# The first layer of a vision tower: loops written out, a new order on all engines, and the column term of the distances as two bfloat16 products

## The diff under test

All groups are written out; `body(g)` runs for g from -2 to 8 on every engine, and a step whose group does not exist is left out. The pixel steps run further ahead: the first three turns and two products of group g+2 stand in the body of group g. The ring's uses follow a list (`turns`), and the second norm's transposes of group g stand at the end of body g between the rows of group g+1. The columns' term is no longer made from squares: GpSimd splits minus half of the squared norm, which VectorE holds per row, into three parts that bfloat16 holds exactly; 48 such columns (four images) are turned by one more transpose, and two bfloat16 products an image with a 0/1 mask add them up for both halves of rows.

```diff
-        sqT = l.sb("xnT_sq", [D, GI, SP])
+        part = l.sb("neg_half_sq_parts", [TP, 2, 2, 3, HG])
+        cols = l.sb("neg_half_sq_rows", [NROW, 2, TP], BF16)
+        which = l.sb("image_mask", [NROW, 2, HG, TP], BF16)
...
+        turns = (("turn", 0, 0), ("turn", 1, 0), ("dots", 0, 0), ("dots", 1, 0), ("turn", 2, 0), ("dots", 2, 0), ("dots", 3, 0), ("turn", 3, 0),
+                 ("mix", 0, 0), ("dots", 4, 0), ("dots", 5, 0), ("dots", 6, 0), ("mix", 1, 0), ("dots", 7, 0), ("mix", 2, 0), ("mix", 3, 0),
+                 ("rows", 0, 1), ("rows", 1, 1), ("rows", 2, 1), ("scores", 0, 0), ("rows", 3, 1), ("scores", 1, 0), ("scores", 2, 0), ("scores", 3, 0))
...
+                def three_parts(g, h):
...
+                    pool.wait_ge(sqr, 4 * g + 2 * h + 2)
+                    nc.gpsimd.tensor_tensor(round16[:, 0, :, :], src, zeros, ALU.add).then_inc(partr, 1)
+                    pool.wait_ge(partr, done + 1)
+                    nc.gpsimd.tensor_tensor(rest[:, :, :], src, round16[:, 0, :, :], ALU.subtract).then_inc(partr, 1)
+                    pool.wait_ge(partr, done + 2)
+                    nc.gpsimd.tensor_tensor(round16[:, 1, :, :], rest[:, :, :], zeros, ALU.add).then_inc(partr, 1)
...
+                    nc.gpsimd.tensor_tensor(part[:, h, :, 2, :], across(rest[:, :, :]), across(round16[:, 1, :, :]), ALU.subtract).then_inc(partr, 1)
...
+                    rstds(g, 0, True)
+                    rstds(g, 1, True)
+                    three_parts(g, 0)
+                    rstds(g, 2, True)
+                    rstds(g, 3, True)
+                    three_parts(g, 1)
...
-                        nc.tensor.matmul(o, xnT[:, b, q * TP:(q + 1) * TP], xnT[:, b, :], start=True, stop=False)
-                        x = nc.tensor.matmul(o, nhalf[:, :], sqT[:, b, :], start=False, stop=True)
+                        nc.tensor.matmul(o[:, q, :], xnT[:, b, q * TP:(q + 1) * TP], xnT[:, b, :], start=q == 0, stop=False, skip_group_check=True)
+                    for i in range(2):
+                        x = nc.tensor.matmul(o[:, :, i * TP:(i + 1) * TP], which[:, i, b % HG, :], cols[:, b // HG, :].unsqueeze(1).broadcast_to([NROW, 2, TP]), start=False, stop=i == 1, skip_group_check=True)
...
+                    turn0(g, 0)
+                    logits(g - 1)
+                    T(g + 1, 3)
+                    co_turn(0)
+                    turn0(g, 1)
+                    M(g + 1, 2)
+                    co_layer(0)
                     dots(g, 0)
+                    T(g + 1, 4)
...
+                    tokens_rows(g + 1, 2)
+                    scores(g, 0)
+                    tokens_rows(g + 1, 3)
+                    T(g + 2, 2)
+                    scores(g, 1)
+                    scores(g, 2)
+                    M(g + 2, 1)
+                    scores(g, 3)
...
-                    nc.scalar.copy(o, slot(f"turn{k}")[:, 0:2 * SP])
-                    nc.scalar.activation(sqT[:, 2 * k:2 * k + 2, :].rearrange("p i n -> p (i n)"), slot(f"turn{k}")[:, 0:2 * SP], ACT.Square).then_inc(xtr, 1)
+                    x = nc.scalar.copy(xnT[:, 2 * k:2 * k + 2, :].rearrange("p i n -> p (i n)"), slot("turn", g, k)[:, 0:2 * SP])
+                    if k % 2:
+                        x = nc.scalar.copy(cols[:, k // 2, :], slot("turn", g, k)[0:NROW, 2 * SP:2 * SP + TP])
+                    x.then_inc(xtr, 1)
```

More of the change, by code:

```diff
@@ L248, in _ @@
                 nc.vector.memset(co["apad"][:, :, :], 0.0)
+HG = GI // 2
+NROW = 6 * HG
 def embed_and_attend(nc, m, t, keep, pixels, co, front):
@@ L314, in slot @@
[L314 to L327, removed]
@@ new lines, in embed_and_attend, with slot, take @@
+        uses = [(n, g + o, k) for g in range(-1, NG) for n, k, o in turns if 0 <= g + o < NG]
+        place = {use: i for i, use in enumerate(uses)}
+        reader = {"rows": (hrd, 4), "scores": (xn1tr, 4), "turn": (xtr, 4), "dots": (ds_r, 8), "mix": (h1r, 4)}
+        def slot(n, g, k):
+            return ring[place[n, g, k] % 3]
+        def take(pe, n, g, k):
+            if place[n, g, k] >= 3:
+                stage, of, j = uses[place[n, g, k] - 3]
+                sem, count = reader[stage]
+                pe.wait_ge(sem, count * of + j + 1)
@@ L338, in embed_and_attend, with filled, here @@
+        def filled(eng, n, g, k):
+            eng.wait_ge(full, place[n, g, k] + 1)
+        def here(g):
+            return 0 <= g < NG
         with nc.Block() as block:
@@ L349, in store @@
                     sp.dma_start(t["xn1"][bass.ds(g * GI, GI)].rearrange("b (t p) d -> p b t d", p=TP), xn1[:, :, :, :]).then_inc(stored, 16)
[L351 to L361, removed]
-                        sp.wait_ge(cutr, JP * g + JP)
[L363 to L366, removed]
+                for g in range(NG + 1):
+                    if g + 2 < NG:
+                        sp.wait_ge(cutr, JP * g + JP)
+                        load_pixels(sp, t, pixels, g + 2, g % 2)
+                    if g == 1:
+                        sp.wait_ge(co["steps"], COEF_STEPS * 4 + 2)
+                        sp.dma_start(t["apad"].rearrange("(a p) n -> p a n", p=D), co["apad"][:, :, :]).then_inc(co["stored"], 16)
+                    if g:
+                        store(g - 1)
                 sp.wait_ge(stored, 32 * NG + 32)
@@ L371, in _ @@
             def _(pool):
-                nc.gpsimd.memset(nhalf[:, :], -0.5).then_inc(cst, 1)
+                nc.gpsimd.memset(whichf[:, :, :, :], 0.0).then_inc(pgo, 1)
+                for i in range(6):
+                    pool.wait_ge(pgo, 1 + i)
+                    nc.gpsimd.affine_select(out=whichf[:, i // 3, :, :], in_=whichf[:, i // 3, :, :], compare_op=ALU.not_equal, fill=1.0,
+                                            base=-HG * i, pattern=[[-1, HG], [0, TP]], channel_multiplier=1).then_inc(pgo, 1)
+                pool.wait_ge(pgo, 7)
+                nc.gpsimd.tensor_copy(which[:, :, :, :], whichf[:, :, :, :]).then_inc(cst, 1)
                 nc.gpsimd.memset(h0T[:, :, SP - 1:SP], 0.0).then_inc(cst, 1)
@@ L404, in _ @@
[L404 to L408, removed]
+                def three_parts(g, h):
+                    across = lambda x: x.rearrange("p b q -> p q b")
+                    zeros = zerot[:, 0:2].unsqueeze(1).broadcast_to([TP, HG, 2])
+                    done = 12 * g + 6 * h
+                    src = nhsq[:, HG * h:HG * h + HG, :]
+                    pool.wait_ge(sqr, 4 * g + 2 * h + 2)
[4 more added lines that the diff above has]
+                    nc.gpsimd.tensor_tensor(round16[:, 1, :, :], rest[:, :, :], zeros, ALU.add).then_inc(partr, 1)
+                    if g:
+                        pool.wait_ge(xtr, 4 * g - 2 + 2 * h)
+                    nc.gpsimd.tensor_tensor(part[:, h, :, 0, :], across(round16[:, 0, :, :]), across(zeros), ALU.add).then_inc(partr, 1)
+                    pool.wait_ge(partr, done + 3)
+                    nc.gpsimd.tensor_tensor(part[:, h, :, 1, :], across(round16[:, 1, :, :]), across(zeros), ALU.add).then_inc(partr, 1)
+                    nc.gpsimd.tensor_tensor(part[:, h, :, 2, :], across(rest[:, :, :]), across(round16[:, 1, :, :]), ALU.subtract).then_inc(partr, 1)
@@ new lines, in _ @@
+                coefficient_root(nc, pool, co, 0)
+                for g in range(NG):
+                    rstds(g, 0, True)
[4 more added lines that the diff above has]
+                    three_parts(g, 1)
+                    if g == 0:
+                        coefficient_root(nc, pool, co, 1)
+                    rstds(g, 0, False)
+                    if g == 0:
+                        coefficient_root(nc, pool, co, 2)
+                    rstds(g, 1, False)
+                    if g == 0:
+                        coefficient_root(nc, pool, co, 3)
+                    rstds(g, 2, False)
+                    rstds(g, 3, False)
@@ L412, in T @@
                 def T(g, jp):
+                    if not here(g):
+                        return
                     u = JP * g + jp
                     pe.wait_ge(cutr, u + 1)
-                    if not (isinstance(g, int) and u == 0):
+                    if u:
                         pe.wait_ge(evAC, u * 2)
@@ L429, in M @@
                     pe.wait_ge(evB, u + 1)
-                    if not (isinstance(g, int) and u == 0):
+                    if u:
                         pe.wait_ge(evO, u)
                     for c, n in enumerate(CH):
-                        x = nc.tensor.matmul(pO[:, 0:2 * ROWS], wT[0:n * PX, c, :], xT[0:n * PX, jp % 2, c, :], start=c == 0, stop=c == len(CH) - 1)
+                        x = nc.tensor.matmul(pO[:, 0:2 * ROWS], wT[0:n * PX, c, :], xT[0:n * PX, u % 2, c, :], start=c == 0, stop=c == len(CH) - 1)
                     x.then_inc(tokM, 1)
                 def tokens_rows(g, k):
-                    take(pe, g, f"rows{k}")
+                    if not here(g):
+                        return
+                    take(pe, "rows", g, k)
                     if k == 0:
```

(230 more changed lines are left out.)

271 lines of the change are left out of this document (76 added, 195 removed).

## The program it belongs to

```python
tokens = einsum('bsd,hd->bsh', patches, W) + b            # 196 patches of 588 pixels, 128 features
h = concatenate([cls, tokens], axis=1) + pos              # 197 rows an image
x = layernorm(h)
sq = sum(x * x, axis=-1)
dist2 = maximum(sq[:, :, None] + sq[:, None, :] - 2 * einsum('bse,bte->bst', x, x), 0)
attn = softmax(exp(-dist2), axis=-1)
h = h + einsum('bst,bte->bse', attn, x)
x1 = layernorm(h)
S = softmax(x1 @ Wg, axis=-1)                             # router of the first feed-forward
...                                                       # experts, a Toeplitz mixer, a second feed-forward
```

## Where the time went without the edit

| | |
|---|---|
| median of 3 runs | 1553.43 us (1553.28 to 1559.17) |
| profiled execution | 1551.86 us, span 1550.1 us, granted clock 0.946 |
| TensorE matmul / weight load busy | 1376.5 us / 1193.2 us |
| VectorE / ScalarE / GpSimd busy | 1023.7 / 884.2 / 540.1 us |
| `M` products (L433), busy in all | 134.2 us |

### Profiler output for the unedited kernel

One profiled execution on the slowest core, in us unless ns is written; L12 is line 12 of the kernel. 1 busy time (PEld: TensorE's weight loads), 2 busy tenths in 40 slices (PEclk: granted clock), 3 DMA queues, 4 the chain that ended last, 5 costly groups with the idle time before them and its releaser, 6 DMA issues. The chain is left out here.

```text
span 1550.1 us, 30419 instructions
## 1 busy us (share of the span) xinstructions
PE 1376.5 (89%) x9020; PEld 1193.2 (77%) x9020; DVE 1023.7 (66%) x3935; ACT 884.2 (57%) x2030; POOL 540.1 (35%) x581
## 2 busy tenths in 40 slices
PE   2799989989984799898999589997999999999998
PEld 2698889889884576665666467775999999999997
DVE  0576665666666877879777567223777777777776
ACT  2467766756753477786777779212444444444443
POOL 0111220221123155343454400003555555565553
PEclk9999999989976899999999889998999999999999
DMA  5304321431114514232332343672111111111110
GB/s 173 142 1 146 132 74 71 137 107 43 30 43 119 171 54 117 86 98 55 111 96 63 88 137 115 188 242 68 37 41 46 41 35 46 46 33 43 46 36 15
DMA packets 171403, 130.69 MB, mean 84 GB/s; under 512 B 10325, under 2 KB 166276, under 8 KB 168628
## 3 DMA queue, kind: packets, MB, share of 16 engines
q1 hardware_dynamic: 171316, 129.70, 27.9%
HBM read 96.87 MB, written 32.81 MB: 84 GB/s over the span
## 5 line engine op out<-in xcount | busy, mean ns | idle before, releaser
L1848 PE MATMUL ps_f<-f_xnT_parts,l_wide 128*128 128x384 f32 x891 | 180.1, 346 | 1.6 <-DVE f_h L2074 1.6
L1836 POOL TENSOR_TENSOR f_lexp<-f_consts,f_lsub 128x24 f32<-128x24 f32 x33 | 137.8, 4175 | 90.6 <-DVE f_lsub L2024 90.6
L1848 PEld LDWEIGHTS ps_f<-f_xnT_parts,l_wide 128*128 128x128 f32 x891 | 151.3, 188 | 1.8 <-issue 1.8
L433 PE MATMUL ps_tokens<-pixelsT,patch_wT 112*128 112x224 f32 (+1 forms) x560 | 134.2, 393 | 10.0 <-ACT pixelsT L565 6.1
L1051 POOL TENSOR_TENSOR expert_rows_parts<-expert_rows,expert_rows_parts 98x512 fp32r<-98x512 f32 x64 | 82.7, 1293 | 165.1 <-ACT expert_rows_parts L1243 164.7
L433 PEld LDWEIGHTS ps_tokens<-pixelsT,patch_wT 112*128 112x128 f32 (+1 forms) x560 | 114.9, 212 | 15.2 <-ACT pixelsT L565 7.8
L1934 ACT ACTIVATE f_gate<-ps_f 128x384 f32<-128x384 f32 x132 | 65.0, 492 | 104.5 <-PE ps_f L1848 103.3
L386 POOL TENSOR_TENSOR ln_var_eps<-ln_meanvar,ln_eps 99x4 f32<-99x4 f32 x64 | 13.2, 207 | 296.1 <-DVE ln_meanvar L721 294.9
L1858 PE MATMUL ps_f<-l_down,f_hidden 128*128 128x128 f32 x792 | 110.2, 283 | 0.1
L1091 PE MATMUL ps_e_hidden<-expert_in,e_w 128*128 128x392 f32 x256 | 99.1, 517 | 0.7 <-DVE expert_in L1361 0.7
L1858 PEld LDWEIGHTS ps_f<-l_down,f_hidden 128*128 128x128 f32 x792 | 96.0, 192 | 4.2 <-DVE f_hidden L2064 0.3
(11 more groups left out here) (212 smaller groups left out, 3521.1 us busy)
## 6 DMA issues: line engine op xcount, KB each, us to landing
pixels<-in_x SPq DMA_DIRECT2D x24, 1200.5 KB
toeplitz<-scratch_apad SPq DMA_DIRECT2D x128, 153.1 KB
wanted_tokens<-scratch_slots SPq DMA_DIRECT2D x16, 606.4 KB
scratch_h<-front_rows SPq DMA_DIRECT2D x8, 792.0 KB
scratch_xn<-xn SPq DMA_DIRECT2D x8, 792.0 KB
xn_rows<-scratch_xn SPq DMA_DIRECT2D x8, 792.0 KB
h_rows<-scratch_h SPq DMA_DIRECT2D x8, 792.0 KB
front_rows<-scratch_xs SPq DMA_DIRECT2D x16, 396.0 KB
```

The costliest lines, as they stand in the source:

```text
L433: x = nc.tensor.matmul(pO[:, 0:2 * ROWS], wT[0:n * PX, c, :], xT[0:n * PX, jp % 2, c, :], start=c == 0, stop=c == len(CH) - 1)
L1836: nc.gpsimd.tensor_tensor(lexp[:, :, :].rearrange("p j e -> p (j e)"), cons[:, 2, :], lsub[:, :, :].rearrange("p j e -> p (j e)"), ALU.pow ...
L1848: x = nc.tensor.matmul(psum(s)[:, 0:COL], w["wide"][:, a, c], xnp[:, b, :], start=p == 0, stop=p == 2)
```

## Measured

New time over old: 0.9725, so faster.

| | before | after |
|---|---|---|
| median | 1553.36 us | 1513.65 us (4 runs, 1503.5 to 1517.2) |
| ratio | | 0.9725, 95% interval 0.9683 to 0.9767 |
| profiled execution, span | 1551.86 us, 1550.1 us | 1515.97 us, 1514.1 us |

A forecast was written before the change was run, and what follows sets the result against it. TensorE was taken to bound the kernel; column term and boundary savings bring a group from 57.5 to about 48.5 us, 63 us over seven groups, plus a few in the prologue: 1489 us, range 1462 to 1522 us.

The forecast's parts named there:

- less work on ScalarE: In the groups: the squares, 16.8 us in all, leave ScalarE; off the bound, but frees the engine that TensorE waits for.
- the three savings: Per group: cheaper column products 2.5 to 3.8 us, boundary idle and lost clock 4 to 7 us, squares off ScalarE.
- The order's part: At the group's boundary: spread xn1 transposes and no loop end give back half to three quarters, 4 to 7 us a group.
- The first failed step: In the distances: sixteen bfloat16 products replace float32 ones of 5.3 us, two more transposes 0.2 us; net 2.5 to 3.8 us a group.
- The few microseconds of the prologue: Before the groups: the prologue with its pixel steps interleaved gives a few us beyond the 63 us of seven groups.
- The second failed step: In the last group: the sum counted 63 us over seven groups and gave no term for a lower clock there.
- The third failed step: In the groups before the change: three pairs of 115 us each, 57.5 us a group, falling to about 48.5 us.
- The named way to be slower: Between norm and distances, twice a group: GpSimd's six dependent operations stall TensorE 10 us a group, giving 1570 us; slower 0.04.

## Review

### Why the prediction was right, and where it was wrong

It forecast 1489 us within 1462 to 1522, from a cheaper column term, a better order on TensorE and less work on ScalarE, and the kernel took 1513.65 us, 2.8% less than before. Faster was right, and so was TensorE as the engine that sets the time; the size was not: 40 us came where 64 were forecast. That the time lies in the range owes something to luck: one of the three savings was enough to bring it there.

**The main cause of the gain is the new order.** The new order with the old float32 column term took 1505.1 us, no more than the full change, against 1552.2 us for the kernel before. Writing the loops out in the old order gave 1543.2 us, 9 us less; the order then gives the other 38 us. What the parts of the order give singly (pixel steps further ahead, the list of the ring's uses, the second norm's transposes between the rows) was not measured. The old order with loops written out and the new column term took 1574.5 us, 31 us more than with the old term.

**The order's part was forecast rightly.** It said that a wait of 3.1 us for ScalarE's copy, one of 1.9 us on issue, and a low clock behind them would give back 4 to 7 us a group. With the float32 term and the loops written out, a group falls from 50.99 us at a clock of 0.97 in the old order to 45.56 us at 1.00 in the new, 5.4 us, and one with a larger fall of the clock from 54.3 to 47.2 us; against the kernel before, with its loops, the six groups came down from 53.1 to 46.2 us each. TensorE's idle in a group went from 3.66 to 0.24 us. The few microseconds of the prologue came too: 4.6 us.

**The first failed step is the column term**: sixteen bfloat16 products in place of sixteen float32 ones were to save 2.5 to 3.8 us a group. At the full clock they save 1.46 us (45.56 to 44.10). The group without any term takes 40.20 us, so the new term costs 3.9 us where 1.4 to 2.7 and 0.2 for two transposes were put down. The timeline shows it, first without the term, then with it (four records of an image's distances, then the two bfloat16 products):

```profile
133.58 0.83 PE L473 MATMUL ps_ring<-xnT 128*99 128x198 f32 x4
134.25 2.06 PE L430 MATMUL ps_tokens<-pixelsT,patch_wT 126*128 126x224 f32 x10
```

```profile
130.74 0.84 PE L508 MATMUL ps_ring<-xnT 128*99 128x198 f32 x4
131.50 0.37 PE L510 MATMUL ps_ring<-neg_half_sq_rows,image_mask 24*99 24x198 bf16 x2
131.81 0.56 PE L487 MATMUL ps_ring<-ident,xn 99*128 99x99 f32 x4
```

The pair of bfloat16 products takes 0.31 us up to the next product, 0.15 us each, and it starts 0.76 us behind the distances' start and not 0.67; the row of its weight loads shows a wait on issue:

```profile
131.50 0.16 PEld L510 LDWEIGHTS ps_ring<-neg_half_sq_rows,image_mask 24*99 24x99 bf16 x2 [0.26 <-issue]
```

That is 0.40 us an image, 3.2 us a group; the rest of the 3.9, 0.7 us, was not taken apart; the two transposes lie in it. The two loads, of 24 rows and 99 columns, take 0.08 us each. The Trainium skill, in "TensorE: Matmul & The Clock Gate", section "LDWEIGHTS (loading the stationary operand)", says that a load's time goes by its columns and not by its rows, by its figure an estimate of 0.08 us for 99 columns; this trace agrees with the figure.

**The second failed step is the clock in the last group**, which the sum left out. That group has no pixel steps, before and after. It took 44.7 us against 36.8 before, with TensorE's idle nearly the same (7.5 and 7.0 us) and its granted clock at 0.58 against 0.78, between 1.2 and 2.4 GHz and mostly at the lower. The same order with the float32 term had 37.6 us at 0.73. With 5.3 us of useless float32 products added to that group alone it took 40.5 us at 0.81; the kernel took 1503.2 us, but of the 12.7 us between the two profiled spans only 4.2 lie in that group, and 10.4 behind it, in unchanged code. Why the clock stays low with the bfloat16 term is open. Too little work is not the reason by itself: the same order without any column term has less work still, and its last group took 33.9 us at 0.80. And in the changed kernel's last group TensorE was busy without a pause for 18.7 us at half clock:

```profile
401.69:420.42 18.73, 18.73 (x65) 13.07 (x65) 8.43 (x33) 8.17 (x31) 2.65 (x10) 0.50 0.00 0
```

The same page of the Trainium skill, section "What's actually happening", says that the low clock is the default and activity releases it. The group with the added products agrees; in the stretch above the clock stayed at half although TensorE was busy throughout, and there the measurement decides.

What the cheaper term saves in the other groups, about 6 us over the five full ones, was so lost again.

**The third failed step is the period before.** The sum started from 57.5 us a group, from stretches of 115 us that were taken for pairs of groups, though nothing in them marked a group's start. The router's products, one block a group, lie 318.4 us apart over six groups, 53.1 us each. So the fall to 45.3 us was 7.7 us a group and not 9, though the forecast level of 48.5 us was itself too high: ScalarE and VectorE were put near 38 us and thought to stop the gain, and took 34.5 us. That ScalarE no longer makes the squares was said to free the engine that TensorE waits for; with the squares back in the new order TensorE's idle in a full group was the same 0.24 us, so this brought nothing.

**The named way to be slower** was GpSimd's chain of six operations, stalling TensorE 10 us a group. In the new order TensorE has no wait on it in the full groups. In the old order the new term did make the kernel slower, but that wait was 0.3 us in a full group; the granted clock, 0.87 where the better groups had 0.97, took 5.6 us a group. What the prediction put at nothing is the making of the 0/1 mask on GpSimd at the start: the first pixel transpose waits 7.6 us for GpSimd's constants and starts at 33.9 us, against 29.1 us in the same order with the old term; 1.5 of these 4.8 us are left at the first router block.

### What to carry to other kernels

Measure a repeating stage from one instruction of a pass to the same one of the next, not from a window of round length. Price a small product by what TensorE's timeline gains when it is absent: 24 rows of bfloat16 took nearly three quarters of the time of the full float32 product that they replaced. Where TensorE has idle stretches, a cheaper form of its work can come back as a lower clock: the bfloat16 term did so in the old order (0.97 to 0.87 in a group) and in the last group (0.73 to 0.58), while leaving the term out did not (0.80). So close the idle first, by order, and read the clock of every stretch after cutting work; tested apart, the order and the written-out loops gave all of the gain here.

### What was not expected of the hardware

Adding work made a stretch shorter: 16 float32 products, 5.3 us, took the last group from 44.7 to 40.5 us as the granted clock rose from 0.58 to 0.81. Without them TensorE ran there for 18.7 us without a pause at half clock. In the old order, about 43 us of added float32 products cost 19.7 us, while in the dense new order removing as many gave 36.5. Why groups of one kernel with the same work differ (44.1 us at a clock of 1.00, 47.4 at 0.93), and what keeps the clock low in the last group, was not settled.
